# DLRM tower on one core: ids spread two groups ahead, transposes distributed over the layers, product copies in pieces of two

### What is the reference?

```python
e = jnp.stack([tbl_0[ids[:, 0]], tbl_1[ids[:, 1]], ..., tbl_25[ids[:, 25]]], axis=1)   # 512 x 26 x 128
all_vecs = jnp.concatenate([r_dense_proj[:, None, :], e], axis=1)                      # 512 x 27 x 128
interactions = jnp.einsum('bnd,bmd->bnm', all_vecs, all_vecs)
rows, cols = np.triu_indices(27, k=1)
z = jnp.concatenate([r_dense_proj, interactions[:, rows, cols]], axis=1)
h = jnp.concatenate([z, r_dense_proj], axis=1)                                         # 512 x 607
h = jnp.maximum(h @ W_top1 + b_top1, 0.0)                                              # 512
h = jnp.maximum(h @ W_top2 + b_top2, 0.0)                                              # 256
y = h @ W_top3                                                                         # 1
```

### What does the change do?

Two lists of ids are spread ahead of the lookups rather than one, and VectorE's list for group 1 has the subtractions ahead of the comparisons. Transposes 6 to 15 take other places in TensorE's list, and their copies other places in those of VectorE and ScalarE; 12 matmuls on zeros stand behind the first dot products instead of 8. The main copies of products signal after two copies instead of four. The amount of other work is the same.

```diff
--- before.py
+++ after.py
@@ -80,10 +80,11 @@
         SLOT_AT.append(SLOT_AT[-1] + (PC[p] // 2 if p == 0 else PC[p]))
         BUILT_TO.append(sum(PC[:p + 1]))
 
+    LEFT, RIGHT = (0, 1), (2, 3)
     NU = len(UNITS)
     COLD = [f for unit in UNITS for f in unit if f is not None]
     assert sorted(COLD + [f for g in HOT_GROUPS for f in g]) == list(range(F))
-    UNITS_AFTER = [[], [0], [1, 2], [3], [4, 5], []]
+    UNITS_AFTER = [[], [0], [1, 2], [3], [4, 5], [6, 7]]
     DVE_UNITS = (9, 11, 13, 15)
 
     def moved_by_dve(s):
@@ -217,14 +218,14 @@
             a = j % 2 * COLS + first - COL0
             return own[:, a:a + (CHUNKS - 1) * step + 1:step, :]
 
-        def gram_main(copy, t, j):
-            for g in range(4):
+        def gram_main(copy, t, j, quads):
+            for g in quads:
                 last = copy(gram[QUAD * g:QUAD * g + SLOTS, t % 2, :, bass.ts(j, QUAD)],
                             gram_columns(j, SUFFIX_COLUMNS[g], SLOTS))
             return last
 
-        def gram_over(copy, t, j):
-            for g in range(4):
+        def gram_over(copy, t, j, quads):
+            for g in quads:
                 rows = SUFFIX_FROM[g]
                 last = copy(gram[QUAD * g:QUAD * g + rows, t % 2, :, bass.ts(j, QUAD)],
                             gram_columns(j, PREFIX_COLUMNS[g], rows))
@@ -422,32 +423,35 @@
             pe.wait_ge(ident_ready, 1)
             pe.wait_ge(still_ready, 1)
             spread_ids(0)
-            stay_warm(ps_t[1], 8)
+            stay_warm(ps_t[1], 3)
+            spread_ids(1)
+            stay_warm(ps_t[1], 5)
             look_up_first()
-            spread_ids(1)
+            spread_ids(2)
             for p in range(1, NG):
                 look_up(p)
-                if p + 1 < NG:
-                    spread_ids(p + 1)
+                if p + 2 < NG:
+                    spread_ids(p + 2)
                 for s in UNITS_AFTER[p]:
                     transpose_unit(s)
             dot_products(0)
-            transpose_unit(6)
-            transpose_unit(7)
             transpose_unit(8)
-            stay_warm(ps_m[0], 8)
+            transpose_unit(9)
+            stay_warm(ps_m[0], 12)
             dot_products(1)
             layer1(0)
+            transpose_unit(10)
             layer2(0)
-            for s in range(9, 12):
-                transpose_unit(s)
+            transpose_unit(11)
             layer3(0)
             dot_products(2)
             layer1(1)
+            transpose_unit(12)
             layer2(1)
-            for s in range(12, 16):
-                transpose_unit(s)
+            transpose_unit(13)
             layer3(1)
+            transpose_unit(14)
+            transpose_unit(15)
             dot_products(3)
             layer1(2)
             layer2(2)
@@ -490,13 +494,13 @@
                 dve.wait_ge(transposed, s + 1)
                 move_unit(copy, s).then_inc(xT_dve, 1)
 
-            def take_main(t, j):
+            def take_main(t, j, quads):
                 dve.wait_ge(dots, t + 1)
-                gram_main(copy, t, j).then_inc(main_dve, 1)
+                gram_main(copy, t, j, quads).then_inc(main_dve, 1)
 
             def take_over(t, j):
-                dve.wait_ge(main_dve, 2 * t + j + 1)
-                last = gram_over(copy, t, j)
+                dve.wait_ge(main_dve, 4 * t + 2 * (j) + 2)
+                last = gram_over(copy, t, j, range(4))
                 if j == 1:
                     last.then_inc(gram_dve, 1)
 
@@ -528,7 +532,11 @@
                 build(0, c)
             take_lo(0, 0, 0)
             take_lo(0, 0, 1)
-            for p in range(1, NG):
+            for i in range(4):
+                take_lo(1, i // 2, i % 2)
+            for c in range(PC[1]):
+                build(1, c)
+            for p in range(2, NG):
                 build(p, 0)
                 for c in range(1, 5):
                     take_lo(p, (c - 1) // 2, (c - 1) % 2)
@@ -541,38 +549,46 @@
             nc.vector.tensor_tensor(w1d[:, 0, :], w1d[:, 0, :], w1d[:, 1, :], ALU.add).then_inc(w1d_added, 1)
             dve.wait_ge(bias_in, 32)
             dve.wait_ge(gram_zeroed, 1)
-            take_main(0, 0)
-            take_main(0, 1)
+            take_main(0, 0, LEFT)
+            take_main(0, 0, RIGHT)
+            take_main(0, 1, LEFT)
+            take_main(0, 1, RIGHT)
             take_over(0, 0)
             take_over(0, 1)
-
+            take_unit(9)
+
+            take_main(1, 0, LEFT)
+            take_main(1, 0, RIGHT)
+            take_main(1, 1, LEFT)
             relu1(0, 0)
-            take_main(1, 0)
+            take_main(1, 1, RIGHT)
+            take_over(1, 0)
             relu1(0, 2)
-            take_main(1, 1)
-            take_over(1, 0)
+            take_over(1, 1)
             relu2(0)
-            take_over(1, 1)
-            take_unit(9)
             take_unit(11)
             take_y(0)
 
+            take_main(2, 0, LEFT)
+            take_main(2, 0, RIGHT)
+            take_main(2, 1, LEFT)
             relu1(1, 0)
-            take_main(2, 0)
+            take_main(2, 1, RIGHT)
+            take_over(2, 0)
             relu1(1, 2)
-            take_main(2, 1)
-            take_over(2, 0)
+            take_over(2, 1)
             relu2(1)
-            take_over(2, 1)
             take_unit(13)
+            take_y(1)
             take_unit(15)
-            take_y(1)
-
...
@@ -630,13 +646,13 @@
                          ps_t[s % 2][:, 0, :].rearrange("p (k q s) -> p k q s", k=2, s=2)).then_inc(denseT_ready, 1)
                 move_unit(copy, s).then_inc(xT_act, 1)
 
-            def take_main(t, j):
+            def take_main(t, j, quads):
                 act.wait_ge(dots, t + 1)
-                gram_main(copy, t, j).then_inc(main_act, 1)
+                gram_main(copy, t, j, quads).then_inc(main_act, 1)
 
             def take_over(t, j):
-                act.wait_ge(main_act, 2 * t + j - 1)
-                last = gram_over(copy, t, j)
+                act.wait_ge(main_act, 4 * t + 2 * (j - 2) + 2)
+                last = gram_over(copy, t, j, range(4))
                 if j == 3:
                     last.then_inc(gram_act, 1)
 
@@ -664,38 +680,44 @@
 
             act.wait_ge(bias_in, 32)
             act.wait_ge(gram_zeroed, 1)
-            take_main(0, 2)
-            take_main(0, 3)
+            take_main(0, 2, LEFT)
+            take_main(0, 2, RIGHT)
+            take_main(0, 3, LEFT)
+            take_main(0, 3, RIGHT)
             take_over(0, 2)
             take_over(0, 3)
-            take_unit(6)
-            take_unit(7)
             take_unit(8)
 
+            take_main(1, 2, LEFT)
+            take_main(1, 2, RIGHT)
+            take_main(1, 3, LEFT)
+            take_main(1, 3, RIGHT)
             relu1(0, 1)
-            take_main(1, 2)
+            take_over(1, 2)
             relu1(0, 3)
-            take_main(1, 3)
-            take_over(1, 2)
+            take_unit(10)
+            take_over(1, 3)
             relu2(0)
-            take_over(1, 3)
-            take_unit(10)
-
...
```

More of the change, by code:

```diff
@@ L543, in _ @@
             dve.wait_ge(gram_zeroed, 1)
-            take_main(0, 0)
-            take_main(0, 1)
+            take_main(0, 0, LEFT)
+            take_main(0, 0, RIGHT)
+            take_main(0, 1, LEFT)
+            take_main(0, 1, RIGHT)
             take_over(0, 0)
             take_over(0, 1)
+            take_unit(9)
+            take_main(1, 0, LEFT)
+            take_main(1, 0, RIGHT)
+            take_main(1, 1, LEFT)
             relu1(0, 0)
-            take_main(1, 0)
+            take_main(1, 1, RIGHT)
+            take_over(1, 0)
             relu1(0, 2)
-            take_main(1, 1)
-            take_over(1, 0)
+            take_over(1, 1)
             relu2(0)
-            take_over(1, 1)
-            take_unit(9)
             take_unit(11)
             take_y(0)
+            take_main(2, 0, LEFT)
+            take_main(2, 0, RIGHT)
+            take_main(2, 1, LEFT)
             relu1(1, 0)
-            take_main(2, 0)
+            take_main(2, 1, RIGHT)
+            take_over(2, 0)
             relu1(1, 2)
-            take_main(2, 1)
-            take_over(2, 0)
+            take_over(2, 1)
             relu2(1)
-            take_over(2, 1)
             take_unit(13)
+            take_y(1)
             take_unit(15)
-            take_y(1)
-            take_main(3, 0)
+            take_main(3, 0, LEFT)
+            take_main(3, 0, RIGHT)
+            take_main(3, 1, LEFT)
             relu1(2, 0)
-            take_main(3, 1)
+            take_main(3, 1, RIGHT)
+            take_over(3, 0)
             relu1(2, 2)
-            take_over(3, 0)
             take_over(3, 1)
@@ L666, in _ @@
             act.wait_ge(gram_zeroed, 1)
-            take_main(0, 2)
-            take_main(0, 3)
+            take_main(0, 2, LEFT)
+            take_main(0, 2, RIGHT)
+            take_main(0, 3, LEFT)
+            take_main(0, 3, RIGHT)
             take_over(0, 2)
```

(34 more changed lines are left out.)

### What does the profiler show before the change?

How to read it: one execution, slowest core, us unless ns; L and a number is a source line. 1 busy time by engine, 2 the same in 40 slices (tenths; PEclk the granted TensorE clock), 3 DMA queues, 4 the chain that set the end, 5 groups by cost and what they waited for, 6 DMA issues and landing times.

```text
span 164.4 us, 2586 instructions
## 1 busy us (share of the span) xinstructions
PE 120.1 (73%) x1047; PEld 101.3 (62%) x1047; DVE 75.8 (46%) x165; ACT 56.2 (34%) x136; POOL 64.0 (39%) x68
## 2 busy tenths in 40 slices
PE   2991399319951995099808998549995997699794
PEld 1970278117821783088506787449994996599592
DVE  3845930494039501970099520640177059227311
ACT  3407000740067004900394002680077038325510
POOL 4887777777776720064175600476000000000000
PEclk9999659965997589858995799987999999999999
DMA  4999999929822110001011100011000000000000
GB/s 131 239 247 268 268 256 243 220 58 333 261 65 57 41 34 0 0 16 48 2 32 36 48 0 0 20 48 48 20 0 4 4 0 0 0 4 4 0 0 0
DMA packets 6267, 12.55 MB, mean 76 GB/s; under 512 B 2760, under 2 KB 3272, under 8 KB 6128
## 3 DMA queue, kind: packets, MB, share of 16 engines
q1 hardware_dynamic: 4160, 8.12, 19.0%
q0 software_dynamic: 1920, 3.94, 9.4%
q10 hardware_dynamic: 176, 0.34, 0.7%
HBM read 12.39 MB, written 0.00 MB: 75 GB/s over the span
## 4 chain that ended last, share of the span: by engine, by line
PE 65%; ACT 15%; DVE 14%; issue 3%; DMA 1%; ACTq 0%
PE ps_big L332 31%; PE ps_big L372 10%; PE ps_m L393 8%; DVE one_hot L479 5%; DVE lo L486 5%; ACT table_mem L229 4%; PE ps_big L315 3%; PE ps_t L352 3%; ACT hi L600 3%; PE ps_m L391 3%; PE ps_m L303 2%; PE ps_t L420 2%; PE ps_m L420 2%; ACT table_mem L222 2%; ACT ids_b L622 2%
## 5 line engine op out<-in xcount | busy, mean ns | idle before, releaser
L289 POOL DMA_INDIRECT vecs<-in_tbl,idx x60 | 63.2, 1053 | 49.6 <-PE ps_t L352 32.5
L479 DVE TENSOR_SCALAR one_hot<-ids_b,row_no 125x1024 fp32r<-125x1024 f32 (+1 forms) x52 | 34.6, 695 | 43.8 <-ACT ids_b L622 40.8
L332 PE MATMUL ps_big<-one_hot,hi 125*128 125x512 f32 x84 | 40.5, 482 | 13.0 <-DVE lo L486 13.0
L332 PE MATMUL ps_big<-one_hot,lo 125*128 125x512 f32 x84 | 39.1, 465 | 0.0
L332 PEld LDWEIGHTS ps_big<-one_hot,hi 125*128 125x128 f32 x84 | 20.2, 241 | 18.8 <-DVE one_hot L479 6.8
L352 PE MATMUL ps_t<-ident,vecs 128*128 128x128 f32 x60 | 10.1, 306 | 19.3 <-ACT xT L212 17.9
L622 ACT COPY ids_b<-ps_m 125x512 f32<-125x512 f32 x11 | 6.0, 589 | 53.6 <-PE ps_m L303 53.6
L332 PEld LDWEIGHTS ps_big<-one_hot,lo 125*128 125x128 f32 x84 | 20.0, 238 | 4.6
L352 PEld LDWEIGHTS ps_t<-ident,vecs 128*128 128x128 f32 x60 | 7.5, 156 | 21.0 <-issue 20.9
L393 PE MATMUL ps_m<-table_mem 128*128 128x128 f32 x128 | 16.9, 275 | 0.0
L372 PEld LDWEIGHTS ps_big<-xT 128*64 128x64 f32 x512 | 15.3, 138 | 2.3 <-issue 1.2
(11 more groups left out here) (43 smaller groups left out, 84.0 us busy)
## 6 DMA issues: line engine op xcount, KB each, us to landing
table_mem<-in_tbl SPq DMA_DIRECT2D x8, 448.0 KB
table_mem<-in_tbl SPq DMA_DIRECT2D x2, 560.0 KB
table_mem<-in_w_pairs SPq DMA_DIRECT2D x1, 1024.0 KB, 7.4
vecs<-in_tbl,idx POOLq DMA_INDIRECT x60, 3.2
table_mem<-in_W_top SPq DMA_DIRECT2D x2, 256.0 KB, 4.1
table_mem<-in_W_top SPq DMA_DIRECT2D x1, 512.0 KB, 7.1
table_mem<-in_tbl SPq DMA_DIRECT2D x8, 52.0 KB
table_mem<-in_tbl SPq DMA_DIRECT2D x1, 280.0 KB
```

The source lines that it names most:

```text
L289: nc.gpsimd.indirect_dma_start(vecs[:, t % 2, COLD.index(f), :], None, tables[f], bass.IndirectOffsetOnAxis(ap=idx[:, t, f:f + 1].bitcast( ...
L332: last = nc.tensor.matmul(ps_big[:, 2 * (p % 2) + i, :], part_of(part, p, i, c), hot[:, i, :], start=(c == 0 and part is hi), stop=(c == P ...
L479: nc.vector.tensor_scalar(dst, src, row, None, ALU.is_equal).then_inc(one_hot_ready, 1)
```

### How long did it take before?

| | |
|---|---|
| median of 3 runs | 167.15 us (165.96 to 167.63) |
| the profiled execution: time, span | 166.16 us, 164.4 us |
| busy in the span: TensorE, VectorE, ScalarE, GpSimd | 120.1, 75.8, 56.2, 64.0 us |
| mean granted TensorE clock | 0.885 of full speed |
| lookups of the groups (L315, L332) | 7.45 to 99.4 us |
| first dot products (L372) to the end | 99.9 to 164.4 us |

### What was predicted before the run?

TensorE's order was taken to bound the stretch, with lookups waiting on late id spreading. Savings of 27 + 8 - 1 + 4.5 + 2 = 40.5 us from 167.15 gave about 126.5 us, 8 times in 10 between 120 and 136.

### What happened to the run time?

The edit saved 29.6% of the run time.

The changed kernel takes 117.88 us (median of 4 runs, 116.97 to 118.03), the kernel before 167.39 us (4 runs): a ratio of 0.704, 95% interval 0.698 to 0.710. The profiled execution has a span of 116.1 us, where the one before had 164.4.

The account below looks back on a forecast made before the run.

Parts of the forecast that it names:

- a clock that stays up gives about 2 us in each of four groups: 8: Lookups behind the gaps: 32 matmuls take 9.9 us at mean clock 0.75, 7.8 at 1.00; 8 us saved.
- the sum: Whole kernel: 27 + 8 - 1 + 4.5 + 2 = 40.5 us saved from 167.15 us.
- Gaps fall from 37 to 10 us: 27 saved: Five gaps ahead of lookups: ids spread two groups ahead leave about 1.5 us each, the first some 3.7.
- 4.5 saved: First dot products' end to the second's start, 9.2 us: unit 6 moved before ScalarE's 16 copies, which remain (4.5 us).
- About 1 us each: 2: Next two distances between dot product starts (14.1, 15.5 us): transposes under layers and shorter pieces before relus save 2 us.
- the last 20 us stay: End of the kernel: its last 20 us were to stay as they were, with nothing saved.
- Transposes 6 and 7: Now ahead of the dot products in TensorE's order: a cost of 1 us in the forecast.
- The way to slower: Lookup groups: VectorE or late tables hold each as before, transposes 6 and 7 and warming matmuls lengthen the path; 169 us, slower 0.02.
- The rival that the clock still falls: Lookups: TensorE's clock still falls, costing the 8 us; called rather likelier than the way to slower, no chance of its own.

### Why was the prediction wrong?

The direction and the main mechanism were right, and the size was short: 126.5 us predicted, with a range of 120 to 136, and 117.88 measured, a gain of 49.5 us where 40.5 were forecast.

**The main cause of the result** is that ids are spread two groups ahead. With that alone (and VectorE's subtractions for group 1 moved ahead of its comparisons) the kernel before went from 167.26 to 125.94 us, and the changed kernel without it took 158.77. It works twice. First, the preparation of the next group runs beside the lookups instead of after them: VectorE's comparisons and subtractions, 5.3 us of a 7 us gap, and, in the gaps ahead of groups 3 and 4, ScalarE's hi parts and moves into `xT`, which stood behind the ids in its list. The four gaps between groups 1 to 5 fell from 29.7 to 5.0 us. Second, TensorE, which had stood idle for 4.6 to 6.4 us in one stretch before each group, keeps its clock. In the kernel before it was granted about half speed (1.2 of 2.4 GHz) for the first 5 us of each group's lookups, a mean of 0.50 to 0.54. The window of the first 5 us of group 1's lookups (length, busy times of TensorE, weight loads, VectorE, ScalarE and GpSimd, then the granted clock):

```profile
19.30:24.30 5.00, 5.00 (x12) 3.94 (x13) 2.60 (x4) 0.00 (x0) 3.99 (x4) 0.51 1.05 256
```

Matmuls of the same group from the timeline, two early and two late (start us, us, engine, line):

```profile
20.30 0.63 PE L332 MATMUL ps_big<-one_hot,hi 125*128 125x512 f32 x1
20.72 0.63 PE L332 MATMUL ps_big<-one_hot,lo 125*128 125x512 f32 x1
...
25.11 0.39 PE L332 MATMUL ps_big<-one_hot,lo 125*128 125x512 f32 x1
25.34 0.40 PE L332 MATMUL ps_big<-one_hot,hi 125*128 125x512 f32 x1
```

On average over ten and more of them it took 0.427 us from one matmul's start to the next at the low clock, and 0.227 us once the clock was up. Filling two of the old gaps with matmuls on zeros, with the gaps within 0.2 us of their old length, brought those groups' lookups from 9.8 and 9.9 to 7.5 us with the granted clock at 1.00, and the kernel from 167.26 to 161.22 us. The Trainium skill, page "TensorE: Matmul & The Clock Gate", section "Wait — 56ns, not 53.3ns?", has 426.7 ns from start to start at the low clock and 215.7 ns at the high one for 512 columns; the trace agrees with the first (427 ns) and has 227 ns for the second in these float32r matmuls.

**The step that failed** is the term "a clock that stays up gives about 2 us in each of four groups: 8". It measured 11.9 us: 2.4, 2.6, 2.2, 2.3 and 2.4 in five groups. Two slips made it small. The full-speed price was taken from the first group, 4.9 us for 20 matmuls or 7.8 for 32; those stand 0.24 us apart, for a reason not looked into, while the matmuls of the later groups stand 0.227 us apart in the timeline of the kernel before, once their clock is up, or 7.3 for 32. That slip cost the sum 1.5 us. The fifth group, 11.52 us for 40 matmuls, was left out, though its lookups had a clock of 0.80, near the 0.75 of the others; that cost 2.4. With 11.9 in place of 8 the sum is 44.4 and the time 122.8 us, inside the range. So this term is the largest miss, 3.9 of the 7.8 us by which the span shrank beyond the sum, and half of it; the gaps (1.3), the tiles and the end (1.9) and the two transposes (0.7), all below, add the rest.

**The gaps.** "Gaps fall from 37 to 10 us: 27 saved" measured 28.3 us, but partly by luck. The first gap was put at 3.7 us because group 1's tables must land and be split; it was 0.6 us, as VectorE ended group 1's subtractions at 13.3 us, while TensorE was still at the first group. Against that, the first group ended at 15.04 us instead of 12.23: its lookups now stand behind a second spreading of ids (9.01 us instead of 7.45), and ran at the low clock for longer (6.0 us for the 20 instead of 4.8; the last section has more on this). These two, neither of them foreseen, nearly cancel, and group 1's lookups started at 15.69 us where the sum has 15.9. The four later gaps came to 5.0 us where it has 6. And the path that the prediction gave to every gap, VectorE's comparisons and subtractions last, was that of three of the five; ahead of groups 3 and 4 the chain ran over ScalarE's work and a transpose, behind the same late ids.

**The tiles.** "4.5 saved" between the first two dot products, by moving unit 6 ahead of ScalarE's 16 copies, measured 4.3 us; the further matmuls on zeros cost nothing there, as TensorE still stood idle for 1.3 us behind them, until the copies ended. "About 1 us each: 2" for the next two distances, transposes and shorter pieces together, measured 1.9 + 1.5, and "the last 20 us stay" missed 0.7. With whole copies and the relus in their old places among them the kernel took 120.12 us, 2.2 us more: the transposes alone gave 0.8 + 0.8 of the two distances, and the copies the rest and the 0.6 at the end. In the old order four of ScalarE's main copies stand behind a relu that waits for the end of layer 1, and `ps_big`, needed by the next tile, stays occupied.

**Transposes 6 and 7** ahead of the first dot products were put at 1 us and cost 0.3: they run while ScalarE moves the last group, for which TensorE had waited 0.5 us anyway.

**The way to slower**, that VectorE holds each group as before, did not come true, but it is near: VectorE is busy for all 7.48 us of group 1's lookups, and in the kernel with the early ids alone the lookups of group 2 waited for its last subtraction. In the changed kernel TensorE makes up 87% of the chain of waits. The rival that the clock still falls did not come true either: the granted clock was 1.000 over the span.

### What carries over to other kernels?

Where an engine sits idle between equal stages while others prepare the next one, look at what starts the preparation: here 0.66 us of id spreading for each group, placed one stage too late, cost some 41 us. Price the stage behind such a gap at the clock it will have once the gap is gone, from the steady distance between two starts in that very stage, and count it for every stage. Copies that free a buffer for the next stage belong ahead of work that waits for the present one (with earlier signals, 2.2 us here).

### What did the hardware show that was not expected?

In these traces the granted clock's column can't be trusted at the beginning of a launch. The changed kernel's windows over its first lookups:

```profile
9.00:12.00 3.00, 3.00 (x9) 2.32 (x8) 2.40 (x5) 1.97 (x5) 3.00 (x1) 1.00 1.06 264
12.00:15.00 3.00, 3.00 (x14) 2.17 (x13) 3.00 (x5) 0.46 (x1) 2.19 (x3) 1.00 1.04 262
```

Both read 1.00, but the first holds 9 matmuls and the second 14, and the start-to-start distance changes from 0.43 to 0.24 us at about 12 us. The first is the distance that a granted clock of 0.51 gave in the kernel before, so the array ran at the low rate until then, though TensorE was busy from 3.1 us on. The matmuls on zeros ahead of them say the same, 0.243 us each in this chain (10 in 2.43 us) against 0.117 us where they filled a gap at the high clock (52 in 6.07 us). The moment of the rise moves between kernels that begin with the same instructions. From the first of these 20 lookups to the next spreading of ids it took 6.3, 5.7 and 5.2 us in the timelines of three such kernels (the changed one, the one with whole copies, the one with the ids part alone), and 4.8, 4.8 and 5.6 us in three with the old beginning (before, ids part undone, gaps filled). The Trainium skill's page "TensorE: Matmul & The Clock Gate", section "Part 1: The HAM clock gate", says that the number of slow matmuls at a kernel's start differs between runs of the same kernel. The 5.2 to 6.3 us of three kernels with one beginning agree with it, though no kernel was traced twice. About a microsecond of difference between single traces may therefore be nothing that the kernels differ in.
